# Identity products ahead of several waits of the matrix engine, in a six-stage transformer block

## The diff under test

It adds identity products at the places below and changes nothing of the computation. One place also gains a wait: in the last batch of stage 1, TensorE waits for VectorE's sixth router step before the added product, as that bank holds what this step reads. `self.rel` is stage 4, `not self.rel` stage 1; `self.early` is stage 3, `not self.early` stage 5; `self.follow` is stage 1, whose last batches carry stage 2's router.

```diff
@@ Front.group_logits, Front.tensor (stage 5, ahead of and between the transposes of four token groups)
-                self.net.fill(self.net.bank[4], 0 if self.early else 1)
+                self.net.fill(self.net.bank[4], 0 if self.early else 2)
...
-                self.net.fill(self.net.bank[4], (17, 5, 2, 1)[g])
+                self.net.fill(self.net.bank[4], (20, 8, 6, 4)[g])
@@ ExpertChoice.router_logits (stages 0 and 2, second half of the tokens)
         for t in range(HALF):
+            if h and t == HALF // 2:
+                net.fill(self.bank_of(h), 8, slice(P, 2 * P))
             ins = net.nc.tensor.matmul(self.bank_of(h)[:, t * E:(t + 1) * E], net.half_xnT[h][:, t * P:(t + 1) * P],
@@ TokenChoice.tensor
             if self.front.early and i == 0:
+                net.fill(net.bank[6], 13)
                 self.front.turn(pe, T // GROUP - 1)
...
             r = i - 4 - self.late
+            if r == 0:
+                net.fill(net.bank[i % 2], 6)
             if 0 <= r < T * TOP // RING:
@@ Attention.tensor, first
-            net.fill(spare, 42 if self.rel else 28)
+            net.fill(spare, 52 if self.rel else 28)
...
-                net.fill(spare, (0, 5, 1, 9, 4, 4)[a] if self.rel else (0, 0, 0, 5)[a])
+                net.fill(spare, (0, 9, 7, 9, 4, 4)[a] if self.rel else (0, 8, 3, 5)[a])
                 scores(a, queries=(0, 0))
@@ Attention.tensor, step
+            if started and not self.rel:
+                net.fill(net.bank[7], 8)
             if self.follow and n == B - 1:
+                net.fill(net.bank[0], 8)
                 self.follow.turn_probabilities(pe, 0)
             scores(0, ahead, (n, b))
...
                 values(n, b, i)
+                if self.follow and n == B - 1:
+                    pe.wait_ge(self.follow.router_steps.sem, self.follow.router_steps.at(0, 6))
+                    net.fill(net.bank[4], 1)
```

## The program it belongs to

```python
def reference(...):                                   # x: (8, 256, 128) float32
    x = x + 0.5 * _L0_ffn_ref(_layernorm(x), ...)      # stage 0: 8 experts, each takes its 64 best tokens per batch row
    x = x + _L0_attn_ref(_layernorm(x), ...)           # stage 1: attention in patches, 16 heads of 8
    x = x + 0.5 * _L0_ffn_ref(_layernorm(x), ...)      # stage 2: as stage 0
    x = x + 0.5 * _L1_ffn_ref(_layernorm(x), ...)      # stage 3: each token takes its 2 best of 8 experts, and 8 shared ones
    x = x + _L1_attn_ref(_layernorm(x), ...)           # stage 4: causal attention with relative positions
    x = x + 0.5 * _L1_ffn_ref(_layernorm(x), ...)      # stage 5: as stage 3
    return x

def _L0_ffn_ref(x, gate_w, w1, w2):
    probs = softmax(x @ gate_w)                        # router
    g, m = top_k(probs.transpose(0, 2, 1), 64)         # per batch row and expert
    h = gelu(x[m] @ w1) @ w2
    return zeros.at[m].add(g * h).astype(bfloat16)

def _L1_ffn_ref(x, gate_W, w1_e, w3_e, w2_e, w1_s, w3_s, w2_s):
    top_v, top_i = top_k(softmax(x @ gate_W.T), 2)     # per token
    routed = sum_e gates[:, e] * ((silu(x @ w1_e) * (x @ w3_e)) @ w2_e)
    shared = sum_n ((silu(x @ w1_s) * (x @ w3_s)) @ w2_s) / 8
    return 0.5 * shared + 0.5 * routed

def _L1_attn_ref(x, ...):                              # scores + relative term, causal mask, softmax, values, output
```

## Baseline

| What | Before |
|---|---|
| median of three runs | 1010.65 us (1008.36 to 1012.8) |
| the profiled execution: its own time, span | 1010.41 us, 1008.6 us |
| mean granted TensorE clock of the span | 0.957 |
| TensorE (PE) busy | 912.2 us (90%) |
| VectorE (DVE) busy | 627.1 us (62%) |
| ScalarE (ACT) busy | 428.4 us (42%) |
| chain that ended last | PE 67%, DVE 22%, ACT 5%, issue 3% |
| identity products, line 119, into banks 4 to 7 | 276, 76.4 us, 415 ns mean |
| score maximum, line 1655 | 80, 97.9 us, 1224 ns mean |
| granted clock of 830 to 840 us | 0.72 |
| granted clock of 780 to 790 and 790 to 800 us | 0.72 and 0.77 |
| granted clock of 50 to 60 and 310 to 320 us | 0.83 and 0.83 |

### One profiled run, no edit

The page is one execution under the profiler, slowest core; times in us unless marked ns, Lnnn a source line. Parts: engine busy times, 40 slices in busy tenths (PEclk is TensorE's granted clock), DMA queues, the critical chain, the costliest instruction groups (busy, mean ns, idle before and its releaser), DMA issues.

```text
span 1008.6 us, 21422 instructions
## 1 busy us (share of the span) xinstructions
PE 912.2 (90%) x7801; PEld 707.1 (70%) x7801; DVE 627.1 (62%) x1852; ACT 428.4 (42%) x839; POOL 308.3 (31%) x391
## 2 busy tenths in 40 slices
PE   6899988898889999899999988788888889999996
PEld 3778854665658788688888854455555558988885
DVE  6677545778666877674444447787788458544444
ACT  1332313777634236424455411554444433345542
POOL 5572002003215166106666301000000010476631
PEclk9999997999989999799999999999999789999998
DMA  8900000000000000001111020000000010111114
GB/s 240 285 1 1 2 1 1 1 2 2 2 1 2 1 12 22 12 1 42 42 46 41 21 84 1 2 1 2 1 1 2 1 43 1 33 43 44 46 26 126
DMA packets 27731, 31.23 MB, mean 31 GB/s; under 512 B 5999, under 2 KB 20214, under 8 KB 27632
## 3 DMA queue, kind: packets, MB, share of 16 engines
q1 hardware_dynamic: 22640, 20.55, 6.7%
q0 software_dynamic: 4992, 9.32, 3.5%
HBM read 22.51 MB, written 8.26 MB: 31 GB/s over the span
## 4 chain that ended last, share of the span: by engine, by line
PE 67%; DVE 22%; ACT 5%; issue 3%; POOL 1%; DMA 1%; DVEq 0%; SPq 0%; POOLq 0%
PE bank L1442 9%; DVE score_max L1655 7%; PE banks0to L1402 5%; PE banks0to L1403 5%; PE banks0to L841 5%; PE banks0to L1404 5%; PE banks0to L1946 4%; PE bank L1428 4%; PE banks0to L849 4%; PE bank L860 3%; PE bank L119 3%; PE banks0to L1940 3%; DVE expert_sum L578 2%; PE bank L2035 2%; PE bank L1959 2%
## 5 line engine op out<-in xcount | busy, mean ns | idle before, releaser
L1110 DVE TENSOR_TENSOR hidden<-silu_gate,banks0to 128x512 f32<-128x512 f32 x110 | 75.5, 687 | 142.5 <-PE banks0to L1404 140.8
L1655 DVE TENSOR_REDUCE score_max<-banks0to 128x8 f32<-128x1024 f32 x80 | 97.9, 1224 | 52.8 <-PE banks0to L1946 48.8
L1868 ACT ACTIVATE normed_T<-banks0to 128x1024 f32<-128x1024 f32 x80 | 82.0, 1025 | 94.0 <-PE banks0to L1946 93.2
L1331 ACT COPY hidden<-bank 128x512 f32<-128x512 f32 x110 | 64.6, 587 | 131.5 <-PE bank L1428 131.5
L1442 PE MATMUL bank<-l_w,hidden 128*128 (+1 forms) x880 | 117.7, 277 | 2.7 <-ACT hidden L1331 2.7
L1442 PEld LDWEIGHTS bank<-l_w,hidden 128*128 128x128 f32 x880 | 109.8, 193 | 13.1 <-ACT hidden L1331 3.7
L1293 POOL DMA_INDIRECT stacks_and_choice<-l_ffn_normed,v_tokens x78 | 75.8, 972 | 112.2 <-DVE v_tokens L1280 88.2
L1305 POOL DMA_INDIRECT l_ffn_results<-normed_T,v_tokens x78 | 78.4, 1006 | 73.4 <-DVE normed_T L1131 42.6
L204 POOL TENSOR_TENSOR ln_rstd<-ln_var_eps,minus_half 128x4 f32<-128x4 f32 x24 | 25.5, 1063 | 229.1 <-DVE ln_var_eps L197 229.1
L578 DVE SCALAR_TENSOR_TENSOR expert_sum<-bank,gate,expert_sum 128x128 f32<-128x128 f32 x224 | 63.0, 343 | 51.3 <-PE bank L860 49.7
L119 PE MATMUL bank<-ident_bf 128*128 128x512 bf16 (+1 forms) x276 | 76.4, 415 | 8.7 <-issue 5.0
(11 more groups left out here) (291 smaller groups left out, 1905.4 us busy)
## 6 DMA issues: line engine op xcount, KB each, us to landing
l_w<-in_L_ffn_w_e SPq DMA_DIRECT2D x2, 2048.0 KB, 13.4
stacks_and_choice<-l_ffn_results SPq DMA_DIRECT2D x8, 512.0 KB, 5.4
l_w<-in_L_ffn_w SPq DMA_DIRECT2D x1, 2048.0 KB, 10.1
l_ffn_normed<-stacks_and_choice SPq DMA_DIRECT2D x7, 256.0 KB, 2.3
stacks_and_choice<-l_ffn_normed,v_tokens POOLq DMA_INDIRECT x78, 2.6
l_ffn_results<-normed_T,v_tokens POOLq DMA_INDIRECT x78, 2.3
x_tokens<-in_L_attn_x SPq DMA_DIRECT2D x4, 256.0 KB, 3.6
out_x<-x_tokens SPq DMA_DIRECT2D x4, 256.0 KB, 2.3
```

Source lines behind the costliest of these rows:

```text
L1655: v.reduce_max(out, net.scores[:, 0].rearrange("p r (c k) -> p r c k", c=CH), AX.X).then_inc(self.amax.sem, 1)
L1868: nc.scalar.activation(net.pT[:, i % 2, :, :], net.scores[:, self.key_slot(n, i)], ACT.Exp).then_inc(self.exps.sem, 1)
```

## A guess before measuring

TensorE was taken to bound the kernel, gaining where identity products keep its clock up. Gains by place summed to 16.5 us, of which about six tenths, 10 us, were kept: 1001 us, range 992 to 1009.

## Measured

The kernel now needs 1.3% less time.

The changed kernel takes 995.49 us (median of 4 runs, 994.83 to 1001.18) against 1009.88 us of the kernel before (4 runs). The ratio is 0.9867, with a 95% interval of 0.9837 to 0.9898. Its profiled execution took 995.87 us with a span of 994.1 us, 14.5 us less than before, at a mean granted clock of 0.982 (before 0.957).

A forecast was written before the change was run, and what follows sets the result against it.

The forecast's parts named there:

- What bounds the kernel: Whole kernel: TensorE bounds it, busy 90% of the span, with 67% of the chain that ended last, VectorE 22%.
- What the products cost: At the filled waits: an identity product costs 0.225 us at full clock, 0.42 at half, and delays nothing inside a wait.
- the start of stage 3: Stage 3's start with its sorting: 13 products take 2.9 us and fit the 3.05 us wait; gain 4 us.
- The sum by places: Gains forecast at stage 1's start and last batch, stage 3's and 4's starts, second-half routers, stage 5's front: 16.5 us.
- the start of stage 1: Stage 1's start: 8 products take 1.8 us and fit the 1.83 us wait; gain 3.5 us.
- its last batch: Last batch of stage 1: 8 products fit the 1.91 us wait before the router's transposes; gain 3.5 us.
- stage 4's opening: Stage 4's start: nine products that took 3.79 us at half clock would take 2.0; gain 3 us.
- the two second-half routers: Routers of the second halves: gain 1.5 us together.
- stage 5's front: Front of stage 5: gain 1 us, as extra products partly lie on the path and VectorE is nearly full.
- the cut to six tenths: Whole kernel: about six tenths of the 16.5 us kept, 10 us, since some drops persist or move to the next wait.
- The other side: Stage 5's front, openings of stages 3 and 4: some 50 products at half clock, about 1017 us; slower by over 0.5%: 0.07.

## Review

### Why the prediction was right, and why the gain was larger than its middle

**The main cause.** The kernel became faster because the added products of the identity with itself (109, most of them 512 columns wide), put into waits of the matrix engine (TensorE), keep its granted clock at the higher level (2.4 GHz) over the real work that follows. Over repeated runs the time at the lower level (1.2 GHz) fell from 82.3 us to 35.0 us a run and the span from 1006.6 to 994.4 us. With products of only 8 columns in their place, seven for each wide one, which filled 1.54 us of a wait where the wide ones filled 1.89, the time at the lower level was 90.7 us and the kernel took 1015.64 us, slower than before. So neither the occupied queue nor shifted instants made the gain.

**What bounds the kernel: right.** The prediction said that TensorE's work bounds the kernel and that the clock counts only where that work is last. Where 47.3 us at the lower clock went away, 12.2 us of the span did, a quarter and not the half that TensorE alone would give back. On the chain that ended last, TensorE's share went from 67% of 1008.6 us to 64% of 994.1 us, some 40 us less, and that of VectorE, ScalarE and issue together from 30% to 33%, some 25 us more. So other engines ended last in part of what was given back; how much of the rest is added products that overran their waits was not measured.

**What the products cost: right.** It put a wide product at 0.225 us at full clock, and free as long as it fits a wait. After the change the waits of 1.91 and 3.05 us still have 0.17 and 0.39 us of idle time behind the products, while the one of 1.83 us is filled by 1.89 us with none left. With 26 products instead of 13 at the start of stage 3 they took 0.22 us each, and the kernel needed 998.34 us, 3.6 more than the change; 2.2 us of that show at this place as a later start of the transposes. The Trainium skill, "TensorE: Matmul & The Clock Gate", "Wait — 56ns, not 53.3ns?", gives 215.7 ns from start to start for matmuls of 512 columns in a dense row at the higher level. The trace agrees: 8 took 1.89 us and 26 took 5.79, so each further one took 0.217 us.

**The sum by places: right for the one pair of executions, too high for the mean of many.** It gave 3.5 us to the start of stage 1 (measured 4.0), 3.5 to its last batch (3.9), 4 to the start of stage 3 (3.8), 3 to stage 4's opening (2.6), 1.5 to the two second-half routers (1.4 in stage 2; in stage 0 the low stretch behind the router went away too, but a longer one earlier left that stage even), and 1 to stage 5's front (1.5). That is 16.5 us forecast and 17.3 found at the named places in the first profiles of the two kernels. Part of the 17.3 is luck of this pair: at the start of stage 3 the kernel before spent 13.6 us at the lower clock in its profile, and the three other profiled kernels without wide products there spent 0 to 3.4 us. Stage 4's opening won 2.6 us, and 2.1 of them went again in the step right behind it, where the clock fell in three of five profiles with the opening's products and in one of four without.

**The step that was mis-sized: the cut to six tenths.** The prediction took 10 us of its 16.5, because some drops would persist or move to the next wait. Repeated runs kept 12.2 us of mean span, about three quarters of the sum; the first four runs, with 995.49 us, had shown 14.4 us by their median. So a cut was due, but a smaller one. Its reason held in part. In the first profile of the change no filled place dropped, but 1.4 us were given back before stage 1, 1.2 at the end of stage 2 and 2.1 in stage 4's first step, all without added products, and the untouched low stretch at the end of stage 4 was shorter by 2.3 us: 17.3 less 2.3 in all, less 0.1 in stage 0, is the 14.9 us by which the token counts of stage 5 came earlier. In other profiles filled places did drop: the last batch of stage 1 in two of four. So the kernel took about 995 us and not 1001, inside the range of 992 to 1009, by a mechanism that was foreseen and a discount that was too large.

**The other side did not come.** The case in which the clock falls all the same and the products lie on the path at half clock was priced at 1017 us. The kernels with products of 8 columns in place of the wide ones, where the clock does fall, took 1012.25 and 1015.64 us; with wide products that state was not seen as a whole. In single stretches it was: in one run of the change (1004.35 us) the clock fell in stage 1's last batch although its wait was filled, and 3.4 us were lost there.

**The places are mostly separate.** With stage 1's products alone the mean span was 6.9 us shorter than before, with all others alone 3.2 us; together 10.1 of the 12.2, with about 1 us of uncertainty in each. So most of what one place gains does not hang on the others, though a drop can return just beside a filled place, as in stage 4's first step.

### What to carry to other kernels

Look for stretches at the lower granted clock, and ahead of each for the wait or the run of very narrow matmuls. Fill the wait with wide products up to its length and no further, and count on a quarter to a half of the low-clock time as gain, since another engine ends last in part of it (0.26 us for each us across the two kernels here, 0.31 and 0.46 between runs of the kernel before and of the change). Compare kernels by the granted clock of many runs beside their times: it separates what the change did from the scatter. One profile of each kernel is not enough to say what a place gains; several show which drops come every time. Estimate each place on its own and keep a discount for drops that stay or return beside it; here three quarters of the sum were kept.

### What the runs showed of the hardware

- Most of the scatter between runs of one program is the clock's. The 66 runs of the kernel before spent 58 to 101 us at the lower clock, and their spans follow it with 0.31 us for each us and a correlation of 0.95; the twelve runs of the change go from 991.31 us at a clock of 0.989 to 1004.35 us at 0.974. The Trainium skill, "TensorE: Matmul & The Clock Gate", "What's actually happening", says that the monitor's window is free-running, and that the point of a transition depends on where in it the first matmul lands. Two profiles of the same program with the clock high and low behind the same filled wait could come of that, but no run here shows the window itself.
- Matmuls of 8 columns with bf16 weights took 27 to 31 ns each (91 in 2.43 us, 24 in 0.74 us) and counted as a busy engine in the profile, 9.37 of 10 us, while the granted clock fell. The router's 16 float32 matmuls of 8 columns, 1.85 us at full clock in stage 1, stood ahead of a drop in stages 0, 1 and 2 of the kernel before.
- Leaving out the eight products ahead of the router's transposes in stage 1's last batch, 1.89 us of work that computes nothing, made the kernel 5.9 us slower (1000.61 us against 994.72).
